# Four of eight batches of y stored whole, in rows of 32 KB

**Profiler page.** One profiled execution on the slowest core, in us unless ns is written; L12 is line 12 of the kernel. 1 busy time (PEld: TensorE's weight loads), 2 busy tenths in 40 slices (PEclk: granted clock), 3 DMA queues, 4 the chain that ended last, 5 costly groups with the idle time before them and its releaser, 6 DMA issues.

```text
span 228.0 us, 2487 instructions
## 1 busy us (share of the span) xinstructions
PE 206.6 (91%) x1088; PEld 74.0 (32%) x1088; DVE 85.0 (37%) x106; ACT 24.7 (11%) x62; POOL 3.0 (1%) x12
## 2 busy tenths in 40 slices
PE   7699999999999999999999999999599998987900
PEld 3255556343444333323232232332122322222200
DVE  2000010000010000249498494975841866654910
ACT  2000010001100000222130211302101300111000
POOL 0000040000000000000000000000000000000000
PEclk9979999999999999999999999999859999799555
DMA  6999999999999999999999999999999999999995
GB/s 245 428 429 436 418 441 420 428 434 423 431 434 417 434 428 423 431 428 420 434 434 417 443 427 423 437 420 437 431 420 436 428 428 437 417 437 431 425 443 230
DMA packets 6922, 95.65 MB, mean 420 GB/s; under 512 B 768, under 2 KB 768, under 8 KB 768
## 3 DMA queue, kind: packets, MB, share of 16 engines
q1 hardware_dynamic: 4608, 61.95, 64.1%
q10 hardware_dynamic: 2304, 33.56, 34.5%
HBM read 61.95 MB, written 33.55 MB: 419 GB/s over the span
## 4 chain that ended last, share of the span: by engine, by line
PE 63%; DMA 21%; DVE 11%; ACT 1%; issue 0%; SPq 0%
PE y_ps L218 25%; DVE xs L463 10%; PE bx_ps L255 9%; DMA out_y<-xs 9%; PE m_ps L286 8%; DMA xs<-in_x 8%; PE y_ps L301 8%; PE y_ps L210 7%; DMA xs<-in_w_gq 3%; PE m_ps L277 2%; PE y_ps L211 2%; PE bx_ps L262 1%; PE y_ps L239 1%; ACT m_sb L413 1%; DVE g_scaled L453 0%
## 5 line engine op out<-in xcount | busy, mean ns | idle before, releaser
L463 DVE TENSOR_TENSOR xs<-y_ps,xs 128x1024 f32<-128x1024 f32 x64 | 75.1, 1219 | 40.7 <-PE y_ps L301 40.5
L218 PE MATMUL y_ps<-xs,head_sb 128*128 128x512 f32 x128 | 57.5, 598 | 0.0
L301 PE MATMUL y_ps<-xr,m_sb 16*128 16x512 f32 x256 | 45.8, 678 | 2.4 <-ACT m_sb L413 1.4
L255 PE MATMUL bx_ps<-xs,b_sb 128*32 128x512 f32 x256 | 34.2, 637 | 2.5 <-DMA xs<-in_x 2.5
L218 PEld LDWEIGHTS y_ps<-xs,head_sb 128*128 128x128 f32 x128 | 23.5, 190 | 30.9 <-issue 30.9
L286 PE MATMUL m_ps<-up_sb,g_scaled 128*16 128x512 f32 x256 | 30.2, 604 | 0.2 <-DVE g_scaled L453 0.2
L301 PEld LDWEIGHTS y_ps<-xr,m_sb 16*128 16x128 f32 x256 | 14.6, 192 | 28.9 <-DVE xs L463 12.6
L210 PE MATMUL y_ps<-xs,head_sb 128*128 128x512 f32 x32 | 18.0, 646 | 2.1 <-DMA xs<-in_w_gq 2.1
L255 PEld LDWEIGHTS bx_ps<-xs,b_sb 128*32 128x32 f32 x256 | 6.9, 113 | 25.3 <-issue 25.3
L286 PEld LDWEIGHTS m_ps<-up_sb,g_scaled 128*16 128x16 f32 x256 | 7.1, 99 | 22.4 <-issue 21.2
L490 DVE COPY p_sb<-y_ps 128x512 f32<-128x512 f32 x2 | 1.4, 691 | 30.1 <-PE y_ps L218 30.1
(11 more groups left out here) (34 smaller groups left out, 41.6 us busy)
## 6 DMA issues: line engine op xcount, KB each, us to landing
xs<-in_x SPq DMA_DIRECT2D x16, 2048.0 KB, 20.2
out_y<-xs ACTq DMA_DIRECT2D x16, 2048.0 KB, 21.0
xs<-in_w_main SPq DMA_DIRECT2D x8, 2048.0 KB, 20.0
xs<-in_w_gq SPq DMA_DIRECT2D x4, 1280.0 KB, 11.7
up_sb<-in_up SPq DMA_DIRECT2D x2, 2048.0 KB, 23.0
head_sb<-in_head SPq DMA_DIRECT2D x1, 1104.5 KB, 5.1
xs<-in_b_tab SPq DMA_DIRECT2D x1, 1024.0 KB, 26.2
```

What stands on the lines that cost most here:

```text
L218: mm = nc.tensor.matmul(y_ps[:, j * S:(j + 1) * S], a_sb[:, n, :], w_ring[:, at, j * S:(j + 1) * S], start=(n == 0), stop=(n == C - 1))
L255: mm = nc.tensor.matmul(bx_ps[at:at + TILE, :], b_sb[:, b, c * R:c * R + TILE], chunks(b, c), start=(c < 4), stop=(c >= C - 4))
L301: mm = nc.tensor.matmul(y_ps[:, bank * S:(bank + 1) * S], m_sb[rows, b % 2, i * P:(i + 1) * P], xr[rows, b % 2, :], start=True, stop=True)
L463: nc.vector.tensor_tensor(at, y_ps[:, pair:pair + 2 * S], at, ALU.add).then_inc(y_added, 1)
```

**Starting point.**

- median of 3 runs: 230.08 us (229.82 to 230.14)
- the profiled execution: 229.79 us, span 228.0 us
- TensorE matmul busy: 206.6 us (91%)
- VectorE busy: 85.0 us (37%)
- ScalarE busy: 24.7 us (11%)
- DMA, loads (q1): 61.95 MB, 64.1% of the 16 engines' span
- DMA, stores (q10): 33.56 MB, 34.5% of the 16 engines' span
- x loads, 16 of 2 MB: 20.2 us from issue to landing (median)
- y stores, 16 of 2 MB: 21.0 us from issue to landing (median)

**Reference program.**

```python
Bx = einsum('bni,bri->bnr', x, B[ids])            # rank 16
z = einsum('bnr,bor->bno', Bx, A[ids])
base = einsum('bsi,oi->bso', z, W_org)
q = einsum('bi,ki->bk', z.mean(axis=1), Wq)
coeffs = softmax(einsum('bk,ek->be', q, lora_keys) / sqrt(K))
h = einsum('bsi,eir->bser', z, lora_down)
delta = einsum('be,bser,ero->bso', coeffs, h, lora_up)
return x + base + delta
```

**Modification.** x and y lie in DRAM as (batch, partition, chunk, token) and no longer as (batch, half, partition, chunk, token). A half batch is still 16 KB per partition, now out of a row of 32 KB. Batches 2, 3, 5 and 6 of y are stored by one DMA of 4 MB with rows of 32 KB, issued where the store of the second half was issued. Each store has a semaphore of its own; a load that waited for one of these halves waits for the whole batch.

```diff
-    NB, XH, _, HC, S = x.shape
-    C = XH * HC
+    NB, _, C, S = x.shape
+    XH = 2
+    HC = C // XH
...
-        stored = [sem(f"stored{i}") for i in range(HALVES)]
-        PIECES = [1] * NB
+        stored = [sem(f"stored{n}") for n in range(NB * XH)]
+        WHOLE_Y = (2, 3, 5, 6)
...
+        def half_in_dram(t, b, h):
+            return t[b, :, h * HC:(h + 1) * HC, :].rearrange("p c t -> p (c t)")
+
+        def stored_with(n):
+            return n - n % XH if n // XH in WHOLE_Y else n
...
-                    sp.wait_ge(stored[n % HALVES], 16 * PIECES[(n - HALVES) // XH])
+                    sp.wait_ge(stored[stored_with(n - HALVES)], 16)
...
+                act.wait_ge(y_added, (b * C + (h + 1) * HC) // 2)
+                act.dma_start(half_in_dram(y, b, h), chunks(b, h * HC, HC)).then_inc(stored[b * XH + h], 16)
+
+            def store_whole(b):
+                act.wait_ge(y_added, (b + 1) * C // 2)
+                act.dma_start(y[b, :, :, :].rearrange("p c t -> p (c t)"),
+                              chunks(b, 0, C)).then_inc(stored[b * XH], 16)
...
                 x_rows(b)
-                store(b - 1, 0)
+                if b - 1 not in WHOLE_Y:
+                    store(b - 1, 0)
                 exponentials(b)
-                store(b - 1, 1)
+                if b - 1 in WHOLE_Y:
+                    store_whole(b - 1)
+                else:
+                    store(b - 1, 1)
                 copy_m(b)
```

More of the change, by code:

```diff
@@ L142, in chunks @@
             return xs[:, at:at + n * S]
-        def half_in_dram(t, b, h, first=0, end=HC):
-            return t[b, h, :, first:end, :].rearrange("p c t -> p (c t)")
+        def half_in_dram(t, b, h):
+            return t[b, :, h * HC:(h + 1) * HC, :].rearrange("p c t -> p (c t)")
+        def stored_with(n):
+            return n - n % XH if n // XH in WHOLE_Y else n
         @block.sync
@@ L198, in _ @@
                 load_x(n // XH, n % XH)
-            for i in range(HALVES):
-                sp.wait_ge(stored[i], 16 * sum(PIECES[n // XH] for n in range(i, NB * XH, HALVES)))
+            for n in range(NB * XH):
+                if stored_with(n) == n:
+                    sp.wait_ge(stored[n], 16)
         @block.tensor
@@ L529 @@
     C = D // P
-    XH = 2
     E, _, RE = down.shape
@@ L549 @@
     arrays = {
-        "x": x.reshape(NB, S, XH, C // XH, P).transpose(0, 2, 4, 3, 1),
+        "x": x.reshape(NB, S, C, P).transpose(0, 3, 2, 1),
         "ids": ids.reshape(1, NB),
@@ L568 @@
     y = r.results[0]["out_y"]
-    return y.transpose(0, 4, 1, 3, 2).reshape(NB, S, D)
+    return y.transpose(0, 3, 2, 1).reshape(NB, S, D)
```

**Predicted.** The prediction took the kernel as bound by its DMA transfers. The last store landing 5 to 6 us later, less savings, gave about +4.5 us: 234.5 us, range 229.4 to 237.0.

**Outcome.** The kernel now needs 1.8% more time.

The changed kernel takes 234.58 us (median of 6 runs, 232.88 to 236.76) against 230.11 us before (229.82 to 230.64): ratio 1.0184, 95% interval 1.0159 to 1.0209; the medians lie 4.5 us apart. Runs more than 1.5% above the fastest of their kernel count as slow and bear no argument here: the one of 236.76 us, without which the changed kernel took 232.88 to 236.12 us, and some of the runs further down. The profiled execution took 233.53 us, its span is 231.7 us.

The account below looks back on a forecast made before the run.

Parts of the forecast that it names:

- The kernel is bound by its transfers: Whole kernel: the 16 DMA engines at least 90% busy in every slice but first and last, at about 428 GB/s.
- TensorE has slack before the end: At the end: about 5 us of backlog stand ahead of the last store, so TensorE's path has about 5 us of slack.
- Turns by row: Load and store queues sharing an engine: if they alternate row by row, a 32 KB store row gets two thirds.
- the x load of batch 6's first half lands near 173 us: Load issued 145.48: 9.2 us of solo work left from 145.47; at one third share it lands near 173, before 163.80.
- a wait some 9 us longer: TensorE at that x load: already waited 2.5 us, would wait about 9 us longer; adds would end near 227.
- The engines run dry before the last stores: Near the end: with adds ending near 227, the DMA engines would run out of work before the last stores.
- Half as many rows save some tenths of a us: Four whole stores: no byte removed, rows halved, worth some tenths of a us at most.
- The later release of the first half costs nearly nothing at equal shares: x loads behind a release: stores leave in order and loads queue anyway, so delay costs nearly nothing at equal shares.
- the other side named in the forecast: Queues share by bytes, transfers stay saturated, fewer rows save a little: 229.7 us; chances faster 0.17, within 0.2% 0.25.
- the 5 to 6 us that it states: Last store at the end: lands some 5 to 6 us later, about +4.5 us with savings taken off.

**Why the prediction was right in its main line, and where it failed.**

The change made the kernel slower by 4.5 us (230.11 to 234.58). The main cause is that the DMA engines take turns between the queue of x loads and the queue of y stores row by row: rows of 32 KB against rows of 16 KB gave the stores 66.6% of the engines from 145 to 165 us, where they had 49.9%. The x load of batch 6's first half then took 23.8 us in place of 18.3, TensorE stood 9.2 us for it, and the last stores were ready too late to keep the engines busy. With the stores as before and only two x loads cut to rows of 8 KB the shares were 65.0% and 34.9%, and the kernel took 234.12 us: the ratio of the rows alone is enough for the whole loss. With the four whole stores put back to rows of 16 KB, TensorE's longest wait for x was 3.2 us, and the two faster of four runs took 230.28 and 230.85 us.

- *The kernel is bound by its transfers, and TensorE has slack before the end.* Right, but the slack was too large: about 5 us in the forecast, about 3.3 us in the runs. That the end did not hang on TensorE shows with batches 5 and 6 alone stored whole: the last adds ended 3.3 us earlier and the span stayed (227.8 to 228.0 us). The size shows with the change: the last adds began 7.04 us later and the end came 3.7 us later. The forecast gave the last store 4.9 us of transfer; with the change the last two stores, which find the queue nearly empty, took 6.3 and 6.7 us from issue to landing. The Trainium skill, page "DMA: Bandwidth & Descriptors", section "Anatomy of one DMA — SWDGE (gpsimd) path", gives DMAs issued by GpSimd a fixed part of about 2 us, most of it the confirmation of the write; its formula makes an estimate of 6.8 us for 2 MB, and these stores, though issued by ScalarE, come near it.
- *Turns by row, two thirds to 32 KB rows, the x load of batch 6's first half lands near 173 us, a wait some 9 us longer, the adds end near 227 us.* Right: 66.6%, 170.4 us, 10.8 us of waits in place of 2.5, adds to 224.6 us. The wait came in two parts, 1.6 us for batch 5's second half and 9.2 us for batch 6's first. This traced run was 1.75 us early from the start (first store at 103.44 and not 105.19 us). With batches 2 and 3 alone stored whole the traced run began as before the change (105.46 us), and there the load landed at 173.8 and the adds ended at 227.8. The forecast held that equal rows cannot show the turns; the packets of the kernel before do show them, in stretches shorter than two rows (below). The Trainium skill, page "DMA: Bandwidth & Descriptors", section "Queues, rings and completion order", says that each engine goes round the queues packet by packet; the traces agree in so far as the two queues get equal numbers of rows, 195 to 193.
- *The engines run dry before the last stores.* Right: 59 GB/s from 205 to 210 us, 429 GB/s before.
- *Half as many rows save some tenths of a us.* Not seen: batches 5 and 6 alone, a quarter of y in 32 KB rows, gave a ratio of 0.9994 (0.9983 to 1.0005), which neither shows nor rules out so small a gain.
- *The later release of the first half costs nearly nothing at equal shares, since loads queue behind it anyway.* This is the step that failed. With rows and stores as before, and the x loads of the second halves of batches 6 and 7 alone made to wait until batches 2 and 3 were stored whole, the kernel took 235.18 us (six runs, the three fastest 231.64, 233.65 and 234.89). With whole stores in 16 KB rows the cost is smaller (the two fastest of four runs took 230.28 and 230.85 us), but the trace of the fastest has the same late load. In both the load queue had little left (8.6% and 21.6% of the engines' time from 160 to 165 us): the next load went out only when the whole batch was stored (163.64 us in the first), and landed 14.8 us later, not after the roughly 10 us of its share (29.2 us for three stores are 9.7 us each; the forecast has 9.8). So the other side named in the forecast, 229.7 us at equal shares, was not reached with the rest of this change in place. In the change itself the trace shows no wait for that load, because the load before it was still on its way when it was released (the whole store of batch 2, issued at 136.96 us, landed 24.1 us later, at 161.1; the load of batch 6's first half landed at 170.4); there the rows cost the time. The two costs are therefore not a sum: alone the rows brought 4.0 us, and the release 1.5 to 4.7 us in its three fastest runs.

The forecast of 234.5 us lies closer to 234.58 than its terms deserve. By its own terms a wait 9 us longer less a slack of 5 us puts the last store about 4 us later, not the 5 to 6 us that it states; 5 to 6 us is what the measured slack of 3.3 us would give. Where load and adds did come at the forecast times, with batches 2 and 3 alone stored whole, the end came 7.0 us later than before the change, and the runs took 235.86 us and more.

**What to carry to other kernels.**

Where two queues share full DMA engines, the size of their rows is a priority: doubling the rows of one takes a third of the other's rate, from 50% to 34% here. Larger rows belong on the queue on which the next compute waits (not tried here) or on neither; larger store rows were free where almost all loads had landed (batches 5 and 6). A release that is held back is cheap only as long as the load queue still has work; once it runs empty, the next load starts from rest and takes longer (14.8 us here against about 10 in a full queue beside the stores).

**What the runs showed that was not expected.**

The turn between the queues is a single row. In stretches of 0.7 us of the kernel before (147.0 to 149.1 us; a 16 KB row takes 0.61 us at 428 GB/s over 16 engines), most engines change sides together from one stretch to the next (q1 loads, q10 stores; packets, MB, share of the engines' time):

```profile
q1 hardware_dynamic: 12, 0.20, 65.6%
q10 hardware_dynamic: 6, 0.10, 32.7%
...
q10 hardware_dynamic: 12, 0.20, 65.5%
q1 hardware_dynamic: 5, 0.08, 27.6%
...
q1 hardware_dynamic: 12, 0.20, 65.5%
q10 hardware_dynamic: 5, 0.08, 27.5%
```

The same shows over a longer stretch. Counted from the packets of the traces, the number of engines on the load queue swings with a period of 1.2 us in the kernel before (146 to 164 us), and of 0.9 us where loads in 8 KB rows met stores in 16 KB rows (147 to 168 us): each time one row of either queue. The Trainium skill, page "DMA: Bandwidth & Descriptors", section "Queues, rings and completion order", speaks of turns of typically 9 to 17 descriptors; the turn in these traces is one row, which the profile counts as one packet, and the measurement decides.

A kernel that has lost its backlog may also show TensorE's clock in its time. The kernel before had a mean granted clock anywhere from 0.920 to 0.945 of full speed in 11 runs, and spans of 228.0 to 228.6 us all the same. The changed kernel had spans of 231.1 to 231.7 us at 0.936, and 233.8 and 234.3 at 0.928. In the traces one such difference lies near the start: from 5 to 15 us the granted clock was 0.83 in the kernel before, in part at the lower level of 1.2 GHz, and 1.00 (2.4 GHz) in the changed one, after the same 2.1 us of waiting for weights, and the first store went out at 105.19 and 103.44 us. A backlog would swallow such a shift, and without one the end would see it; that this is what parts the runs of the changed kernel is not shown, as no kernel has traces of both kinds, and longer waits lower the mean clock too.
